# Decoder bias rows as one bf16 product of exact pieces, and a feed-forward that shifts tokens by DMA, in a transformer kernel on one core

## The chip, the cores and the metric

The kernel runs on one core of a Trainium2 chip. The metric is device time in microseconds of one execution of the whole program; lower is better. A core has TensorE (PE; its weight loads are listed apart as PEld), VectorE (DVE), ScalarE (ACT), GpSimd (POOL) and SyncE (SP, which issues the DMAs here). Each works off its own instruction list in order and waits on semaphores. SBUF is the on-chip memory, PSUM the banks that PE writes.

## The reference, cut to what matters

The input x has 128 sequences of 64 tokens of width 128. Four pairs of attention and feed-forward are added to it one after another, against a context of the same shape. Three pieces bear on the change, the "decoder" (`_L3_xattn_ref`) and the feed-forward in each of two layers of `_L3_ffn_ref`:

```python
att = attention_head(inputs, inputs, inputs, Wk1, Wq1, Wv1, use_mask=True)
norm = layer_norm(att + inputs, gamma, beta)
att2 = attention_head(context_sequence, context_sequence, att, Wk2, Wq2, Wv2, use_mask=False)
norm2 = layer_norm(att2 + norm, gamma, beta)
h = jax.nn.leaky_relu(norm2 @ W1 + b1, negative_slope=LEAKY_ALPHA)
ff = h @ W2 + b2
norm3 = layer_norm(ff + norm2, gamma, beta)
return jax.nn.relu(norm3)
...
h = shift_token(x)
mu = h.mean(-1, keepdims=True)
var = h.var(-1, keepdims=True)
h = (h - mu) / jnp.sqrt(var + 1e-05) * lg + lb
h = h @ w1 + b1
a, g = jnp.split(h, 2, axis=-1)
h = a * jax.nn.gelu(g, approximate=False)
x = x + h @ w2 + b2
```

`shift_token` takes the right half of the columns from the token before, and zeros for a sequence's first token.

## The kernel before, in words

The 8192 tokens lie as 64 tiles of 128 tokens in two SBUF tensors X and Y, and are worked in 16 groups of four tiles (512 tokens). The stages run one behind another, with a barrier between them: three small attentions, the decoder (`decoder_layer`, L1012), and twice a local attention (`window_attention`) and a gated feed-forward (`gated_ffn`, L1801). All products are f32, unless a tile's name says bf.

**Decoder.** One block prepares products of weights and constants on PE and DVE. The main block is written as an order by hand: on every engine a function `step(n)` is unrolled for n = 0 to 22 (GROUPS + 7 steps), and in step n each line works on the group n, n-1, ... that it names. A group goes through: normalisation 0 of X into h, its transpose xT (T0), q1 = m1 xT (Q1), scores with a causal mask by query (`scores`, for the maxima on DVE) and once more by key (`scores_by_key`, with the maxima subtracted by a product), exponentials on ACT, and `attend` (L1344), which takes two sets of eight products: probabilities with a column of ones, which gives the sums, and probabilities with the values v1. DVE scales by the reciprocals (att). Attention 2 does the same with att as query (AT, aT) and k2, v2 from the context cg, loaded by SP two groups ahead. POOL adds the residual and scales by gamma; DVE adds attention 2; normalisation 2, transpose T2, hidden W1, and W2 with three parts (bias row, linear part, hidden part). Normalisation 3, gamma and beta on POOL, relu and addition to X on DVE, and normalisation 4 of X into Y for the next stage. A normalisation k is statistics and moments on DVE, `rstd` on POOL (two small operations), an offset on DVE and four ACT operations. `bias_rows` (L1359) multiplies the identity by a bias that stands in all partitions, 512 columns in f32; it is used for V2 (beta) and W2. Eight PSUM banks are shared out by name:

```python
V2, T2, K2, S1, V1, AV2, W2, S2 = (PS[:, b, :] for b in range(8))
W1, T0, Q1, AT, AV1 = T2, K2, K2, S1, V1
```

**Feed-forward.** Four groups are open at once, in pairs; `run_halves` (L256) interleaves the first half of one pair (shift, normalisation, transpose) with the second half of the other in the order `ORDER`, in a loop on the device. The shift of the right half is a product with a matrix (`gf_shift`) and an ACT copy, the left half a POOL copy, both into hs. The second half goes over three chunks of the hidden width (128, 128 and 85 rows): two products of 512 columns, gelu on ACT, addition of the bias and product of the halves on DVE (uT); then w2 by columns, an ACT copy with the bias (yT), four transposes back to tokens and the addition on DVE. In the last layer a second DVE operation adds X, and SP stores xo.

Of the kernel before, what the change touches and what calls it, by code (L numbers as in the profile page):

```python
# [53 lines left out]
for _l in range(2):  # L54
    COLUMNS += [f"F3_{_l}_lg", f"F3_{_l}_lb", f"F3_{_l}_b2"] + [f"F3_{_l}_b1{_k}" for _k in range(2 * NHC)]
# [26 lines left out]
def transformer_program(nc, x, ctxT, mask1, mask2, weights, out):  # L82
    ctx = ExitStack()
    with ctx:
# [927 lines left out]
        def decoder_layer():  # L1012
# [7 lines left out]
                "mp", "mm", "T0", "xT", "q1p", "q1", "v1p", "v1", "s1", "mx1", "t1", "e1", "av1", "rc1", "at", "aTp", "aT",  # L1020
# [20 lines left out]
            with ExitStack() as c:  # L1041
# [5 lines left out]
                ones = sb("ones", [P, 1])  # L1047
# [3 lines left out]
                v1 = [sb(f"v1{l}", [P, T, D]) for l in lanes]  # L1051
# [5 lines left out]
                v2 = [sb(f"v2{l}", [P, T, D]) for l in lanes]  # L1057
# [10 lines left out]
                V2, T2, K2, S1, V1, AV2, W2, S2 = (PS[:, b, :] for b in range(8))  # L1068
                W1, T0, Q1, AT, AV1 = T2, K2, K2, S1, V1
# [7 lines left out]
                with nc.Block() as block:  # L1077
# [9 lines left out]
                    def _(dve):  # L1087
                        nc.vector.memset(ones[:, :], 1.0)
# [993 lines left out]
```

## Time and profile before

| | us |
|---|---|
| median of 3 runs (lowest to highest) | 3244.59 (3243.31 to 3245.75) |
| the profiled execution | 3243.62 |
| its span in the profile | 3241.8 |
| PE / DVE / ACT / POOL busy over the span | 77% / 74% / 50% / 50% |
| decoder, from the first preparing product to the first load of the next stage | 1410.9 to 1747.5 |
| feed-forward of layer 0, from its first load to the next stage's | 2320.8 to 2490.4 |
| feed-forward of layer 1, from its first load | 3066.1 to the end |

Busy time counts matmuls by modelled ends, and matmuls are pipelined: the time that one takes of its engine is read from start to start of what follows. A row of the timeline gives start and length in us, the engine, the line, the operation, what it writes and reads, and in brackets the idle time of that engine before it with what ended it. "x16" counts hardware instructions; an f32 product is two of them.

### The profile page before, as it was taken

How to read it: one execution, taken by the hardware profiler on the slowest of the kernel's cores; microseconds unless marked ns; L12 is line 12 of the kernel's file. 1: busy time of each engine (PE TensorE's matmuls, PEld its weight loads, DVE VectorE, ACT ScalarE, POOL GpSimd, SP SyncE). 2: the span in 40 equal slices, each digit the busy share in tenths (PEclk: the TensorE clock that was granted, in tenths of full speed). 3: DMA queues.
4: the chain of work that ended last, by engine and by line, in shares of the span. 5: the costliest groups of instructions: out<-in, count | busy, mean ns of one | idle time of the engine just before them, and what ended most of it. 6: DMA issues, size and time to landing. Idle time of an engine off the chain costs nothing. (4 is left out here: it accounts for less than half of the span.)

```text
span 3241.8 us, 75581 instructions
## 1 busy us (share of the span) xinstructions
PE 2502.2 (77%) x29047; PEld 1699.1 (52%) x29047; DVE 2410.8 (74%) x5041; ACT 1616.2 (50%) x2712; POOL 1629.8 (50%) x1354
## 2 busy tenths in 40 slices
PE   3555547666665877779994899999797799999798
PEld 2444435444443555556662566666543466666543
DVE  5999978999996999835543778888454788888455
ACT  3555536444442666636663455555342455555443
POOL 3555535544433666635653666666211566666311
PEclk9877768888876998879997999999898899999999
DMA  3000000000000000000000000000000000000001
GB/s 100 11 10 10 8 11 26 11 15 10 11 1 18 12 14 10 5 17 15 18 8 18 1 2 0 0 0 2 9 0 17 1 2 0 0 0 1 9 20 32
DMA packets 31442, 36.70 MB, mean 11 GB/s; under 512 B 10368, under 2 KB 19968, under 8 KB 31104
## 3 DMA queue, kind: packets, MB, share of 16 engines
q1 hardware_dynamic: 31232, 33.80, 3.6%
q8 instruction: 144, 2.36, 0.3%
q14 instruction: 66, 0.54, 0.1%
HBM read 29.60 MB, written 4.19 MB: 10 GB/s over the span
## 5 line engine op out<-in xcount | busy, mean ns | idle before, releaser
L569 POOL TENSOR_TENSOR A_pr<-A_pr,A_rec 128x2048 f32<-128x2048 f32 x96 | 347.4, 3619 | 543.2 <-DVE A_rec L723 543.2
L863 PE MATMUL PS<-ident,A_pr 128*128 128x128 f32 x1536 | 283.3, 346 | 233.1 <-POOL A_pr L569 214.7
L863 PEld LDWEIGHTS PS<-ident,A_pr 128*128 128x128 f32 x1536 | 239.6, 182 | 249.4 <-POOL A_pr L569 231.7
L815 ACT ACTIVATE A_pr<-A_pr 128x2048 f32<-128x2048 f32 x96 | 183.6, 1912 | 329.2 <-DVE A_pr L680 328.5
L1547 POOL TENSOR_TENSOR wa_qk<-wa_qk,wa_tb 128x1024 f32<-128x1024 f32 x128 | 302.2, 2361 | 49.6 <-DVE wa_tb L1618 49.2
L1542 POOL TENSOR_TENSOR wa_qk<-wa_qk,wa_y 128x1024 f32<-128x1024 f32 x128 | 243.6, 1903 | 160.3 <-DVE wa_y L1570 160.3
L1721 PE MATMUL PS<-wa_wqkv,hT 128*128 128x512 f32 x512 | 263.2, 639 | 69.7 <-ACT hT L1665 35.6
L1531 POOL TENSOR_TENSOR h<-h,wa_rden 128x512 f32<-128x512 f32 x128 | 133.5, 1043 | 223.4 <-DVE wa_rden L1604 223.4
L678 DVE TENSOR_REDUCE A_mx<-PS 128x32 f32<-128x2048 f32 x96 | 216.7, 2257 | 32.9 <-PE PS L916 32.0
L721 DVE TENSOR_REDUCE A_sums<-A_pr 128x32 f32<-128x2048 f32 x96 | 218.4, 2275 | 6.0 <-ACT A_pr L815 5.8
L680 DVE TENSOR_TENSOR A_pr<-PS,A_mx 128x2048 f32<-128x2048 f32 x96 | 220.0, 2291 | 3.3
L1613 DVE TENSOR_TENSOR wa_qk<-PS,wa_own_tab 128x1024 f32<-128x1024 f32 x128 | 156.7, 1224 | 83.8 <-ACT wa_sq L1643 80.2
L1643 ACT ACTIVATE wa_sq<-PS 128x1024 f32<-128x1024 f32 x128 | 131.0, 1023 | 125.9 <-PE PS L1721 119.6
L750 ACT ACTIVATE A_pT<-PS 128x2048 f32<-128x2048 f32 x96 | 180.1, 1877 | 20.6 <-PE PS L863 19.9
L1953 PE MATMUL PS<-hT,gf_w 128*128 128x512 f32 (+1 forms) x384 | 177.4, 608 | 2.3 <-DVE gf_uT L1877 2.3
L1721 PEld LDWEIGHTS PS<-wa_wqkv,hT 128*128 128x128 f32 x512 | 94.4, 201 | 155.8 <-issue 124.1
L1657 ACT ACTIVATE wa_oT<-PS 128x256 f32<-128x256 f32 x256 | 84.3, 381 | 173.5 <-PE PS L1749 173.5
L1762 PE MATMUL PS<-wa_wo,wa_oT 128*128 128x128 f32 x1024 | 146.8, 286 | 29.8 <-ACT wa_va L1647 28.0
L1688 PEld LDWEIGHTS PS<-wa_qkT 64*64 64x64 f32 x4096 | 130.9, 136 | 74.0 <-issue 74.0
L211 DVE TENSOR_SCALAR h<-X,mv,rstd 128x128 f32<-128x128 f32 (+1 forms) x384 | 144.2, 438 | 31.6 <-POOL rstd L205 31.4
L218 PE MATMUL PS<-ident,h 128*128 128x128 f32 x576 | 98.2, 297 | 80.2 <-DVE h L211 56.5
L1647 ACT ACTIVATE wa_va<-PS 128x512 f32<-128x512 f32 x128 | 76.4, 597 | 162.7 <-PE PS L1709 162.7
(269 smaller groups left out, 6267.7 us busy)
## 6 DMA issues: line engine op xcount, KB each, us to landing
A_cg<-ctx_t SPq DMA_DIRECT2D x48, 256.0 KB, 2.7
dl_cg<-ctx_t SPq DMA_DIRECT2D x16, 256.0 KB, 2.7
y_rows<-gf_xo SPq DMA_DIRECT2D x16, 256.0 KB, 2.3
A_mraw<-mask_batch SPq DMA_DIRECT2D x16, 128.0 KB, 2.2
early<-weights SPq DMA_DIRECT2D x1, 1860.0 KB, 18.7
wa_wqkv<-weights SPq DMA_DIRECT2D x2, 768.0 KB, 4.2
gf_w<-weights SPq DMA_DIRECT2D x2, 341.0 KB, 3.0
early<-weights SPq DMA_DIRECT2D x1, 530.0 KB, 4.0
```

Of the source, the lines that this page charges most:

```text
L569: nc.gpsimd.tensor_tensor(q, q, rec[n % 2][:, :].unsqueeze(2).to_broadcast([P, 32, SEQ]), ALU.mult).then_inc(sa["pn"], 1)
L678: nc.vector.tensor_reduce(mx[:, :], S, op=ALU.max, axis=AX).then_inc(sa["max"], 1)
L680: nc.vector.tensor_tensor(R, S, mx[:, :].unsqueeze(2).to_broadcast([P, 32, SEQ]), ALU.subtract).then_inc(sa["sub"], 1)
L721: nc.vector.tensor_reduce(sums[:, :], R, op=ALU.add, axis=AX).then_inc(sa["sum"], 1)
L750: nc.scalar.activation(pT[:, :, :, :].rearrange("p t n q -> p (t n q)"), PTP, ACT.Copy).then_inc(sa["pt"], 1)
L815: nc.scalar.activation(pr[n % 2][:, :], pr[n % 2][:, :], ACT.Exp, scale=score_scale).then_inc(sa["exp"], 1)
L863: op = nc.tensor.transpose(PTP[:, c * P:(c + 1) * P], pr[k % 2][:, :].rearrange("p (r t m c) -> p r t m c", r=Q4, t=2, m=2)[:, pair // 2, ...
L1542: nc.gpsimd.tensor_tensor(q, q, r, ALU.mult).then_inc(wa["qkn"], 1)
L1547: nc.gpsimd.tensor_tensor(q, q, tb[k % 2][:, :], ALU.add).then_inc(wa["sum"], 1)
L1613: nc.vector.tensor_tensor(qk[k // T % 2][:, k % T, :].rearrange("p (n d) -> p n d", d=HEAD_DIM), src, heads(own_tab[:, :, :, :]), ALU.mult)
L1721: op = nc.tensor.matmul(QK[:, j * INNER:(j + 1) * INNER], hT[k // T % 2][:, t * P:(t + 1) * P], wqkv[:, j * INNER:(j + 1) * INNER], start= ...
L1953: op = nc.tensor.matmul(wide_banks(l, j)[0:m, :], w1[:, j * HID + at:j * HID + at + m], hT[l][:, :], start=True, stop=True)
```

## The change

**Decoder.** (a) The values v1 and v2 get a 129th column of ones, so `attend` is one set of eight products with 129 columns, the last of which is the sum; the products with a column of ones go. AV1 and AV2 now span two banks each, and the other banks are shared out anew. (b) `bias_rows` multiplies a bf16 matrix of ones by a bf16 tile that holds the bias in three pieces, in the partitions 0, 32 and 64 and zero elsewhere, whose sum is the f32 value. The pieces are made in the preparing block on DVE, for beta and for the bias of W2. (c) Normalisation 4 goes from ACT to DVE (`next_input`), without an offset. (d) The order within a step is new on all engines, and a step fewer is run (0 to 21). PE: K2, attention 1's product of n-1; W2 of n-3; V2 of n; AT of n-1; T0 of n; scores 2 of n-1; Q1 of n; scores by key 2 of n-1; T2 of n-2; scores 1 and V1 of n; attention 2's product of n-1; scores by key 1 of n; W1 of n-2. ACT: normalisation 3 of n-4; exponentials 1 of n-1; hidden of n-3; v2, k2 of n-1; normalisation 0 of n; aT of n-1; xT of n; normalisation 2 of n-2; q1 of n; exponentials 2 of n-1; n2T of n-2; normalisation 1 of n-1; v1 of n. POOL: rstd 0 of n; rstd 4 of n-5; residual of n-1; rstd 2 of n-2; gamma and beta of n-4; rstd 1 of n-1; rstd 3 of n-3; gamma of n-1. SP waits for K2 besides V2 before it loads a context again.

**Feed-forward.** (e) The shift is three DMAs a group from Y to hs on SP, issued three groups ahead: the left half of all tokens, and the right half of tokens 0 to 62 of each sequence into 1 to 63; the rows that stay zero are set once. (f) w2 is multiplied token by token (weights are tiles of uT, the moving operand is w2), so the result needs no transposes; its bias is a further row of w2 against a row of ones in uT. (g) Normalisation goes from DVE to ACT, with an offset on DVE. (h) Groups go one by one through `run_steps`, two a loop pass; hidden chunks alternate between two pairs of banks. (i) In the last layer POOL adds X to Y beforehand, and DVE adds once.

```diff
-V2, T2, K2, S1, V1, AV2, W2, S2 = (PS[:, b, :] for b in range(8))
-W1, T0, Q1, AT, AV1 = T2, K2, K2, S1, V1
+V2, W2, S1, _, S2, _, K2, T2 = (PS[:, b, :] for b in range(8))
+T0, Q1, AT, V1, W1 = S1, S1, S2, K2, T2
+AV1, AV2 = (PS[:, b:b + 2, :].rearrange("p b (x c) -> p (b x) c", x=2) for b in (2, 4))
...
-nc.vector.memset(ones[:, :], 1.0)
+nc.vector.memset(ones_bf[:, :], 1.0)
+for l in lanes:
+    for v in (v1[l], v2[l]):
+        nc.vector.memset(v[:, :, D:D + 1], 1.0)
...
+done = 0
+for src, rows3 in ((w["beta"], beta3), (b2r[:, :], b23)):
+    if done:
+        dve.wait_ge(dl["piece"], done)
+    nc.vector.tensor_copy(rest[:, :], src).then_inc(dl["piece"], 1)
+    done += 1
+    for k in range(3):
+        dve.wait_ge(dl["piece"], done)
+        nc.vector.tensor_copy(part[:, :], rest[:, :]).then_inc(dl["piece"], 1)
+        dve.wait_ge(dl["piece"], done + 1)
+        nc.vector.tensor_copy(rows3[32 * k:32 * k + 1, :], part[32 * k:32 * k + 1, :])
+        nc.vector.tensor_tensor(rest[:, :], rest[:, :], part[:, :], ALU.subtract
+                                ).then_inc(dl["piece"], 1)
+        done += 2
...
+def next_input(g):
+    l = g % 2
+    dve.wait_ge(norms[4]["rstd"], g + 1)
+    for t in range(T):
+        op = nc.vector.tensor_scalar(row(Y, g, t), row(X, g, t), mvt[4][l][:, t, 0:1],
+                                     rst[4][l][:, t:t + 1], ALU.subtract, ALU.mult)
+    op.then_inc(norms[4]["norm"], 1)
...
-def attend(a, g, bank, out_bank, pT, v):
+def attend(a, g, out_rows, pT, v):
     for t, half, s in sequences():
-        nc.tensor.matmul(bank[half, t:t + 1], pT[g % 2][half, t, :], ones[half, :],
-                         start=(t == 0), stop=True, skip_group_check=True)
-    for t, half, s in sequences():
-        op = nc.tensor.matmul(by_tile(out_bank)[half, t, :], pT[g % 2][half, t, :], v[g % 2][half, t, :],
-                              start=(t == 0), stop=True, skip_group_check=True)
+        op = nc.tensor.matmul(out_rows[half, t, 0:D + 1], pT[g % 2][half, t, :], v[g % 2][half, t, :],
+                              start=(t % 2 == 0), stop=True, skip_group_check=True)
...
-nc.tensor.matmul(by_tile(bank), ident[:, :], all_tiles(rows_), start=True, stop=False,
+nc.tensor.matmul(by_tile(bank), ones_bf[:, :], all_tiles(rows_), start=True, stop=False,
...
+for l in lanes:
+    op = nc.gpsimd.memset(uT[l][NHC - 1][64:P, :], 1.0)
+    for row in (0, SEQ):
+        op = nc.gpsimd.memset(hs[l][row:row + 1, :, D // 2:D], 0.0)
...
+def pair(m, k):
+    return 2 * ((m + k) % 2)
...
+if group_exists(i, m + 3):
+    l = (m + 3) % 2
+    if group_exists(i, m + 1):
+        hold(sp, "sp", ln["norm"], gv(i, m + 1))
+    y, right = group_rows(Y, i, m + 3), slice(D // 2, D)
+    sp.dma_start(hs[l][:, :, 0:D // 2], y[:, :, 0:D // 2]).then_inc(shifted[l], 16)
+    for b in range(2):
+        rows = slice(SEQ * b, SEQ * (b + 1) - 1)
+        sp.dma_start(hs[l][rows.start + 1:rows.stop + 1, :, right], y[rows, :, right]
+                     ).then_inc(shifted[l], 16)
...
+def step(i, m):
+    if group_exists(i, m):
+        unit(i, m, 0)
+    if group_exists(i, m + 2):
+        hold(dve, "dve", shifted[m % 2], 48 * i + 48 * (m // 2 + 2))
+        ln_stats(dve, gv(i, m + 2), m % 2, lambda t: hs[m % 2][:, t, :])
+    if group_exists(i, m):
+        unit(i, m, 1)
+    if group_exists(i, m - 1):
+        l = (m - 1) % 2
+        if last:
+            hold(dve, "dve", stored[l], 16 * i + 16 * ((m - 1) // 2 + 1))
+            hold(dve, "dve", gf["xy"], gv(i, m - 1))
+        hold(dve, "dve", gf["w2"], gv(i, m - 1))
+        dst = xo[l][:, :, :] if last else group_rows(Y, i, m - 1)
+        nc.vector.tensor_tensor(dst, OUT[l].rearrange("p (t c) -> p t c", t=T),
+                                group_rows(Y, i, m - 1), ALU.add).then_inc(gf["add"], 1)
+    if group_exists(i, m + 2):
+        l = m % 2
+        hold(dve, "dve", ln["rstd"], gv(i, m + 2))
+        nc.vector.scalar_tensor_tensor(nb[l][:, :], mv[l][:, :, 0], -1.0, rstd[l][:, :],
+                                       ALU.mult, ALU.mult).then_inc(gf["nb"], 1)
+    if group_exists(i, m):
+        unit(i, m, 2)
...
+def step(i, m):
+    if group_exists(i, m):
+        gate(i, m, 0)
+        gate(i, m, 1)
+    if group_exists(i, m + 1):
+        act.wait_ge(gf["hTp"], gv(i, m + 1))
+        nc.scalar.activation(hT[(m + 1) % 2][:, :], HT, ACT.Identity,
+                             scale=column(pre + "lg"), bias=column(pre + "lb")
+                             ).then_inc(gf["hT"], 1)
+    if group_exists(i, m):
+        gate(i, m, 2)
+    if group_exists(i, m + 2):
+        l = m % 2
+        act.wait_ge(gf["nb"], gv(i, m + 2))
+        for t in range(T):
+            op = nc.scalar.activation(h[l][:, t, :], hs[l][:, t, :], ACT.Identity,
+                                      scale=rstd[l][:, t:t + 1], bias=nb[l][:, t:t + 1])
+        op.then_inc(ln["norm"], 1)
...
+def hidden(i, m, k):
+    at, n = HID_CHUNKS[k]
+    if not isinstance(i, int) or chunk(i, m, k) > 2:
+        pe.wait_ge(gf["u"], chunk(i, m, k - 2))
+    for j in range(2):
+        op = nc.tensor.matmul(PS[0:n, pair(m, k) + j, :], w1[:, j * HID + at:j * HID + at + n],
+                              hT[m % 2][:, :], start=True, stop=True)
+    op.then_inc(gf["ag"], 1)
+def step(i, m):
+    if group_exists(i, m):
+        hold(pe, "pe", gf["hT"], gv(i, m))
+        hidden(i, m, 0)
+        hidden(i, m, 1)
+    if group_exists(i, m + 1):
+        pe.wait_ge(ln["norm"], gv(i, m + 1))
+        transposes(HT, h[(m + 1) % 2]).then_inc(gf["hTp"], 1)
+    if group_exists(i, m - 1):
+        l = (m - 1) % 2
+        if group_exists(i, m - 3):
+            hold(pe, "pe", gf["add"], gv(i, m - 3))
+        hold(pe, "pe", gf["u"], chunk(i, m - 1, NHC - 1))
+        for t in range(T):
+            for k, (_, n) in enumerate(HID_CHUNKS):
+                n += k == NHC - 1
+                op = nc.tensor.matmul(OUT[l][:, t * P:(t + 1) * P],
+                                      uT[l][k][0:n, t * P:(t + 1) * P], w2[0:n, k, :],
+                                      start=(k == 0), stop=(k == NHC - 1))
+        op.then_inc(gf["w2"], 1)
+    if group_exists(i, m):
+        hidden(i, m, 2)
...
+w2[HID_CHUNKS[-1][1], NHC - 1] = i["L3_ffn_b2"][l]
```

PE in a steady step of the decoder, from the product Q1 to the values of attention 1, before (`dl_m1` is Q1's weight, `dl_pT2x` the probabilities of attention 2, `dl_ones` the column of ones):

```order
L1432 MATMUL PS<-hT1,dl_m1 128x512
L1346 MATMUL PS<-dl_ones,dl_pT20 64x1 x8
L1349 MATMUL PS<-dl_v20,dl_pT20 64x128 x8
L1320 MATMUL PS<-causal_bf,ident_bf 128x256
L1324 MATMUL PS<-hT1,dl_q11 64x64 x8
L1381 MATMUL PS<-dl_cg0,dl_m2 128x512
L1355 MATMUL PS<-early,hT1 128x128 x4
L1332 MATMUL PS<-dl_causalT,ident_bf 128x256
L1336 MATMUL PS<-dl_q11,hT1 64x64 x8
L1339 MATMUL PS<-ident,dl_nmx11 64x64 x8
L1346 MATMUL PS<-dl_ones,dl_pT11 64x1 x8
L1349 MATMUL PS<-dl_v11,dl_pT11 64x128 x8
```

The same stretch after, from the scores of attention 1 to its values:

```order
L1369 MATMUL PS<-causal_bf,ident_bf 128x256
L1373 MATMUL PS<-hT0,dl_q10 64x64 x8
L1401 MATMUL PS<-early,hT0 128x128 x4
L1395 MATMUL PS<-dl_v21,dl_pT21 64x129 x8
L1381 MATMUL PS<-dl_causalT,ident_bf 128x256
L1385 MATMUL PS<-dl_q10,hT0 64x64 x8
L1388 MATMUL PS<-ident,dl_nmx10 64x64 x8
L1474 MATMUL PS<-dl_n2T0,early 128x512
L1414 MATMUL PS<-dl_cg0,dl_m2 128x512
L1395 MATMUL PS<-dl_v10,dl_pT10 64x129 x8
```

Between the scores by key of attention 1 (L1388) and the product that needs their exponentials (L1395) there now stand W1 and K2, where nothing stood; the products with ones are gone.

DVE in the same steady step, from the scaled attention (`dl_att`) on, before and after:

```order
L1224 TENSOR_TENSOR dl_att0<-PS,dl_rc10 128x512
L1171 SCALAR_TENSOR_TENSOR dl_nbt21<-dl_mvt21,dl_rst21 128x4
L1159 BN_STATS dl_stt10<-dl_n10 128x6 x4
L1165 BN_AGGR dl_mvt10<-dl_stt10 128x2 x4
L1176 TENSOR_REDUCE dl_nmx20<-PS 128x4
```

```order
L1217 TENSOR_TENSOR dl_att0<-PS,dl_rc10 128x512
L1197 BN_AGGR dl_mvt21<-dl_stt21 128x2 x4
L1238 TENSOR_SCALAR Y<-X,dl_mvt40,dl_rst40 128x128 x4
L1191 BN_STATS dl_stt10<-dl_n10 128x6 x4
L1203 SCALAR_TENSOR_TENSOR dl_nbt21<-dl_mvt21,dl_rst21 128x4
L1197 BN_AGGR dl_mvt10<-dl_stt10 128x2 x4
L1208 TENSOR_REDUCE dl_nmx20<-PS 128x4
```

The moments of normalisation 2 and the moved normalisation 4 (L1238) now stand between the scaled attention and the statistics that wait for POOL's residual.

PE in the feed-forward before, from the products with w2 (`gf_uT` to the left of `gf_w`) to the hidden chunks of the next pair (`L1953`):

```order
L1959 MATMUL PS<-gf_uT,gf_w 128x512 x6
L1940 REGISTER_ALU
L218 MATMUL PS<-ident,h 128x128 x4
...
L1965 MATMUL PS<-ident,gf_yT 128x128 x8
L1953 MATMUL PS<-hT,gf_w 128x512 x8
L1953 MATMUL PS<-hT,gf_w 85x512 x4
```

and after, the first two groups:

```order
L218 MATMUL PS<-ident,h 128x128 x4
L2000 MATMUL PS<-hT,gf_w 128x512 x4
L218 MATMUL PS<-ident,h 128x128 x4
L2000 MATMUL PS<-hT,gf_w 85x512 x2
L2000 MATMUL PS<-hT,gf_w 128x512 x4
L218 MATMUL PS<-ident,h 128x128 x4
L2020 MATMUL PS<-gf_w,gf_uT 128x128 x12
```

The shift products and the transposes back (L1965) are gone, and w2 is twelve products of 128 columns a group.

## Rows read from the trace of the kernel before

**Rows 1.** The page, busy us, share of the span and instructions of each engine.
```profile
PE 2502.2 (77%) x29047; PEld 1699.1 (52%) x29047; DVE 2410.8 (74%) x5041; ACT 1616.2 (50%) x2712; POOL 1629.8 (50%) x1354
```

**Rows 2.** Windows: stretch, its length, busy per engine; steady decoder, steady feed-forward of layer 0.
```profile
core 0: us, PE busy (x) PEld busy (x) DVE busy (x) ACT busy (x) POOL busy (x), PEclk, DMA share, GB/s
...
1500.00:1600.00 100.00, 91.54 (x1152) 67.52 (x1148) 51.02 (x292) 70.71 (x166) 60.41 (x76) 1.00 0.06 17
...
2354.00:2470.00 116.00, 111.95 (x336) 51.68 (x335) 62.50 (x192) 47.52 (x74) 19.17 (x36) 1.00 0.00 0
```

**Rows 3.** Timeline of PE, a decoder step; last two rows local attention: start, length.
```profile
1560.37 0.63 PE L218 MATMUL PS<-ident,h 128*128 128x128 f32 x4
...
1565.55 1.12 PE L1360 MATMUL PS<-dl_b2r,ident 128*128 128x512 f32 x2
1566.51 1.05 PE L1355 MATMUL PS<-dl_lin,dl_n2T 128*128 128x128 f32 x8
1567.40 1.06 PE L1355 MATMUL PS<-dl_w2r,dl_hd 128*128 128x128 f32 x8
...
1569.25 0.63 PE L1346 MATMUL PS<-dl_ones,dl_pT 64*64 64x1 f32 x16
1569.74 1.07 PE L1349 MATMUL PS<-dl_v,dl_pT 64*64 64x128 f32 x16
1579.00 0.63 PE L218 MATMUL PS<-ident,h 128*128 128x128 f32 x4
...
2002.79 0.38 PE L1680 MATMUL PS<-causal_bf,ident_bf 128*128 128x512 bf16 x1
2003.09 1.15 PE L1688 MATMUL PS<-wa_qkT 64*64 64x64 f32 x32
```

**Rows 4.** Timeline, the decoder's preparation, first product and end.
```profile
1412.95 0.29 DVE L1091 COPY dl_m<-PS 128x128 f32<-128x128 f32 x1 [1.86 <-PE PS L1083]
...
1417.29 2.07 PE L1381 MATMUL PS<-dl_cg,dl_m 128*128 128x512 f32 x2 [4.37 <-DMA dl_cg<-ctx_t]
...
1744.46 0.16 DVE L1171 SCALAR_TENSOR_TENSOR dl_nbt<-dl_mvt,dl_rst 128x4 f32<-128x4 f32 x1 [1.48 <-POOL dl_rst L1116]
1744.66 1.65 ACT L1260 ACTIVATE Y<-X,dl_nbt,dl_rst 128x128 f32<-128x128 f32 x4 [0.28 <-DVE dl_nbt L1171]
```

**Rows 5.** Groups of instructions in the decoder: busy us, mean ns, idle before.
```profile
L1116 POOL TENSOR_TENSOR dl_rst<-dl_vet,mhalf 128x4 f32<-128x4 f32 x75 | 75.7, 1009 | 6.2
...
L1138 POOL TENSOR_TENSOR dl_n<-dl_att,h 128x512 f32<-128x512 f32 x16 | 20.3, 1267 | 24.1 <-DVE dl_att L1224 24.1
...
L1113 POOL TENSOR_SCALAR dl_vet<-dl_mvt 128x4 f32<-128x4 f32 x75 | 15.2, 203 | 65.0 <-DVE dl_mvt L1165 62.9
```

**Rows 6.** Line L1432, the product Q1: ns shortest/median/longest, first and last start.
```profile
L1432 PEld LDWEIGHTS PS<-hT,dl_m x32: 186/192/192, 1423.6 to 1698.7; 128*128 128x128 f32 x32
```

**Rows 7.** Timeline of the feed-forward, layer 0, one pair of groups.
```profile
2353.27 0.66 PE L218 MATMUL PS<-ident,h 128*128 128x128 f32 x4 [0.69 <-DVE h L211]
...
2354.64 10.89 PE L1953 MATMUL PS<-hT,gf_w 128*128 128x512 f32 x24
...
2356.56 0.69 ACT L1920 ACTIVATE gf_gl<-PS,columns 128x512 f32<-128x512 f32 x1 [1.81 <-PE PS L1953]
...
2357.39 0.75 DVE L1877 SCALAR_TENSOR_TENSOR gf_uT<-PS,columns,gf_gl 128x512 f32<-128x512 f32 x1 [1.48 <-ACT gf_gl L1920]
2358.20 0.30 PEld L1953 LDWEIGHTS PS<-hT,gf_w 128*128 128x128 f32 x2 [0.79 <-DVE gf_uT L1877]
...
2366.23 5.32 PE L1959 MATMUL PS<-gf_uT,gf_w 128*128 128x512 f32 x12
...
2372.67 0.66 PE L218 MATMUL PS<-ident,h 128*128 128x128 f32 x4 [0.68 <-DVE h L211]
```

**Rows 8.** The page, DMA issues: count, KB each, median us from issue to landing.
```profile
A_mraw<-mask_batch SPq DMA_DIRECT2D x16, 128.0 KB, 2.2
```

**Rows 9.** Timeline of POOL and DVE near the decoder's end.
```profile
1721.83 1.26 POOL L1144 TENSOR_TENSOR dl_n<-dl_n,early 128x512 f32<-128x512 f32 x1
1721.90 1.22 DVE L1171 SCALAR_TENSOR_TENSOR dl_nbt<-dl_mvt,dl_rst 128x4 f32<-128x4 f32 x1 [1.18 <-POOL dl_rst L1116]
```

More of the change, by code:

```diff
@@ L1149, in step @@
[L1149 to L1152 removed]
+                            if live(n - 1):
+                                scaled(n - 1)
+                        for n in range(GROUPS + 6):
                             step(n)
@@ L1304, in step @@
                             if live(n):
-                                copy("q1p", "q1", n, q1[n % 2][:, :], Q1)
-                        for n in range(GROUPS + 7):
+                                values(1, n, v1, V1)
+                        for n in range(GROUPS + 6):
                             step(n)
@@ L1894, in _, with unit @@
-                        for lane in gf_lane:
-                            dve.sem_inc(lane, 1)
-                        run_halves(dve, ORDER, first, second)
+                        def unit(i, m, k):
+                            n = HID_CHUNKS[k][1]
+                            hold(dve, "dve", gf["gl"], chunk(i, m, k))
+                            nc.vector.scalar_tensor_tensor(uT[m % 2][k][0:n, :], PS[0:n, pair(m, k), :],
+                                                           column(pre + "b1", k)[0:n], gl[(m + k) % 2][0:n, :],
+                                                           ALU.add, ALU.mult).then_inc(gf["u"], 1)
@@ L1927, in _, with gate, step @@
-                        run_halves(act, ORDER, first, second)
+                        def gate(i, m, k):
+                            n = HID_CHUNKS[k][1]
+                            act.wait_ge(gf["ag"], chunk(i, m, k))
+                            nc.scalar.activation(gl[(m + k) % 2][0:n, :], PS[0:n, pair(m, k) + 1, :], ACT.Gelu,
+                                                 bias=column(pre + "b1", NHC + k)[0:n]).then_inc(gf["gl"], 1)
+                        def step(i, m):
+                            if group_exists(i, m):
[8 more added lines that the diff above has]
+                                gate(i, m, 2)
+                            if group_exists(i, m + 2):
+                                l = m % 2
[4 more added lines that the diff above has]
+                                op.then_inc(ln["norm"], 1)
@@ L1971, in transformer_program @@
+                        run_steps(pe, 2, step)
         stages = [
```

479 lines of the change are left out of this document (197 added, 282 removed).

## The prediction, made before the changed kernel ran

> **What bounds the kernel now.** I read the page first: over the whole span PE is busy 77% and DVE 74% [rows 1], so no single engine bounds the program, and each stage has to be read alone. Then the windows by stage: the change touches the decoder and the two feed-forward stages and nothing else. In the steady decoder PE is busy 91.5 of 100 us, ACT 71, POOL 60 and DVE 51, at a granted clock of 1.00, the 2.4 GHz level [rows 2]; in the steady feed-forward PE is busy 112 of 116 us, again at 1.00 [rows 2]. Both are bound by PE. So what counts is, first, how much PE work the change takes out, and second, whether the new order feeds PE as well as the old one did. Last I read the timeline of one decoder step and of one feed-forward pair.
>
> A decoder step is the distance from one transpose of h to the next, 1579.00 - 1560.37 = 18.63 us [rows 3]. At 91.5% PE works 17.05 us of it and idles 1.58. The other engines work, at the shares above, ACT 13.2, POOL 11.3, DVE 9.5 us a step.
>
> **The decoder, part by part.** *Sums of the probabilities.* The eight products with a column of ones take 1569.74 - 1569.25 = 0.49 us [rows 3], twice a step: 0.98 us. They go; the sum is now a 129th column of the product behind them, for which I add nothing (one column in 129).
>
> *Bias rows.* An f32 product of 512 columns takes 1566.51 - 1565.55 = 0.96 us [rows 3], twice a step. The local attention has a bf16 product of the same form, 512 columns with a broadcast operand: 2003.09 - 2002.79 = 0.30 us [rows 3]. Gain 2 x 0.66 = 1.32 us.
>
> *Order.* PE is left with 17.05 - 0.98 - 1.32 = 14.75 us. I walked the new order with the durations of the rows. Score and value products of attention 1 now stand one step ahead of the attention that uses them, W2 one step after W1, so nearly every wait has another engine's result ready: the exponentials of attention 1 are done about 1 us before PE wants them, the maxima of attention 2 about 0.4. One wait is late: the scores of attention 2 need aT, which ACT copies only after the transposes just ahead, some 0.2 us. I take a step of **15.0 us**. ACT gives its fifth normalisation (four tiles, 1.65 us [rows 4]) to DVE, so ACT falls to some 11.5 and DVE rises to some 10.5 us; POOL keeps 11.3. All have cover under 15.
>
> *The ring.* The chain that leads from one step into the next must also fit: scaled attention, residual 1.27 on POOL, then POOL's turn in its order (rstd 0.20 + 1.01 and gaps, 1.4; gamma and beta 2 x 1.27; rstd 1.4) [rows 5], offset 0.2, normalisation 1.65, one copy, normalisation 1.65, exponentials, product of attention 1.0, reciprocal and scaling. The copy, exponentials, reciprocal and scaling I put at 2.5 together. Sum 13.6: below 15.0, by 1.4 only.
>
> *Count.* First to last Q1 product is 1698.7 - 1423.6 = 275.1 us for 15 steps now [rows 6]. After: 4.9 for what follows Q1 in step 0, 11.4 for step 1 (no W2, T2, W1), 12.9 for step 2 (no W2), 12 x 15.0, and 7.2 to Q1 in step 15: 216.4. Gain 58.7.
>
> *Ahead and behind.* The split of two bias vectors into three bf16 pieces is 20 small DVE operations in a row; such a copy takes 0.29 [rows 4], less where the next doesn't depend on it: +5.3 us (4.4 to 6), and nothing hides it, since the main block starts behind it. Within the block the product K2, 2.07 us cold [rows 4], leaves the front: -2. From the last Q1 to the end 47.6 us pass now (1698.7 [rows 6] to 1744.66 + 1.65 [rows 4]); the tail is one long chain through all engines and stays one, a step shorter: -2. **Decoder -57 us.**
>
> **The feed-forward.** A pair of groups takes 2372.67 - 2353.27 = 19.40 us [rows 7]. Out go the shift product and its copy (the shift is a DMA now), the copy of the result with its bias on ACT and the transposes back (bias is a row of ones times a row of w2; the product is made by token at once), and the interleaving of pairs. PE then has per pair 24 passes of 512 columns for the hidden chunks at 0.43 (twelve of this form take 5.32 in [rows 7]) = 10.3; 24 products of 128x128 at 0.89 / 4 = 0.222 (1567.40 - 1566.51 [rows 3]) = 5.3, where 12 passes took 5.2; transposes 1.0. Sum 16.6.
>
> Does it stay fed? A chunk's way is product, gelu, unit, and only then the next product in the same banks: 2354.64, 2356.56, 2357.39, 2358.20 [rows 7], 3.56 us. The tightest place in the new order is hidden 2 of a group, hidden 0 of the next, then hidden 1 in the banks of the first: two chunks cover 2 x 1.72 = 3.44. So 0.1 to 0.2 us a group is lost, and a pair takes 17.0: -2.4, times 8 = -19.2. Given back: +2.6 at the end, where the last group's product stands alone, and +1.7 at the start, where a DMA (2.2 us [rows 8]) and three issues replace one product; one load less, -0.4. That is -15.3 for layer 0. Layer 1 also loses the second DVE addition at its end: -16. **Feed-forward -31 us.**
>
> *The shift's DMAs.* Each group needs three, in runs of 256 B. The rows have that form: the mask, 128 KB in runs of 256 B, lands in 2.2 us [rows 8]. Three of them with their issue take some 4 us; a slot is free when its group has been normalised and is wanted again a group later, about 10 us. SP has nothing else queued but the stores. So I cost them at nothing; if the cover were gone, each group would show it.
>
> **Sum.** The profiled execution took 3243.6 us, 1.0 below the median of the runs shown. -57 - 31 = -88: 3156 us.
>
> **A rule against it.** Two DVE offsets at 1721.90 took 1.22 us together while POOL's multiplication ran from 1721.83 to 1723.09 [rows 9]; at 1744.46 one alone took 0.16 [rows 4]. So a small DVE operation can wait out a POOL operation. The Trainium skill (SBUF — State Buffer, Who interferes with whom) states why: DVE and GpSimd share a port pair under an exclusive lock, taken by a DVE instruction with two SBUF inputs and also by a `tensor_scalar` in a two-port mode. By that rule the trace agrees for offsets; whether it holds for the normalisation that moves to DVE, a `tensor_scalar` that stands just where POOL adds the residual, no row here shows.
>
> **The rivals.** (1) *The ring binds.* If the moved normalisation holds up the residual by its 1.1 us, and offset 1 and the output rows each wait out a POOL operation (0.7 and 0.6), the ring is 13.6 + 2.4 = 16.0, plus small handoffs: 16.3 in place of 15.0. Twelve steps and the tail: +17, 3173 us. For it: [rows 9], and a margin of 1.4 only. Against: offset 1 isn't what norm 1 waits for last in my walk, and POOL's own work is 11.3. (2) *The feed-forward isn't fed.* Gate 0 of a group stands on ACT behind the four-tile normalisation of another; if hidden chunks lose 0.6 us a group more, 2 x 16 x 0.6 = +19: 3175 us. (3) *The order is better than my walk:* no stall at all, and PE work a little below my count, 14.5 a step and 16.6 a pair: 12 x 0.5 + 16 x 0.4 = 12 less, 3144 us. (4) *Slower: the shift binds.* Place: hs in both feed-forward stages. Issue 1.2, landing, statistics 1.3, rstd 1.4, offset 0.2, normalisation 1.65 and waits make a loop over the two slots of some 6 us plus the landing, for two groups. It binds from 11 us of landing, and the kernel is slower than before from 17 us on, where a pair takes 23 us and 16 pairs give back the decoder's 57. At 20 us of landing a pair takes 26, 16 x 6.6 = 106 us over now: 3243.6 - 57 + 106 = 3293 us. Against it stands 2.2 us in the same form. The Trainium skill (DMA: Bandwidth & Descriptors, Specifications) speaks for it: line rate wants 512 B and more, smaller pieces are read, modified and written. By that rule 256 B should be dear; the row at 256 B does not show it, but its data comes from HBM and not from SBUF.
>
> **How the numbers follow.** Forecast 0.60 (its own range 3143 to 3167), ring 0.20, feed-forward starved 0.09, better order 0.08, shift slower 0.03. The range takes in the first four, with the bounds of the split and some 5 us for what I rounded on either side: 3138 to 3181. About 0.2% (6 us) is what a measurement of this kernel can tell from no change. Faster 0.96, same 0.01, slower 0.03.
>
> **What would show it.** Right: a PE step of about 15 us in the decoder with no idle group above 0.4 us a step, bias products near 0.3 us, some 17 us a pair in the feed-forward, and the decoder's preparation 5 us longer. Wrong: PE idle on exponentials of attention 1 (the ring), PE weight loads waiting for the units (feed-forward), or DVE statistics waiting for the shift's DMA.

## The result, and the profile after

The change takes 3149.74 us (median of 4 runs, 3145.98 to 3151.63) where the kernel before takes 3243.95 (4 runs): ratio 0.9707, 95% interval 0.9691 to 0.9724, 94 us faster. The forecast was 3156. The profiled execution took 3151.51 us with a span of 3149.7, against 3243.62 and 3241.8 before.

The page's first part of the changed kernel, which answers to [rows 1]:

```profile
PE 2430.9 (77%) x28887; PEld 1699.9 (54%) x28887; DVE 2401.5 (76%) x5003; ACT 1600.5 (51%) x2708; POOL 1622.0 (51%) x1350
```

PE works 71 us less and its share stays 77%. Laid against the boundaries of the stages (first product of the decoder's preparation, first load of each later stage), the 92.1 us of span went here:

| Stage | Before, us | After, us | Difference | Forecast |
|---|---|---|---|---|
| up to the decoder (not changed) | 1410.9 | 1401.6 | -9.3 | 0 |
| decoder | 336.6 | 282.9 | -53.7 | -57 |
| local attention, layer 0 (not changed) | 573.3 | 574.3 | +1.0 | 0 |
| feed-forward, layer 0 | 169.6 | 156.2 | -13.4 | -15.3 |
| local attention, layer 1 (not changed) | 575.3 | 574.3 | -1.0 | 0 |
| feed-forward, layer 1 | 176.1 | 160.4 | -15.7 | -16 |

The parts that were forecast give 82.8 of the 88. The first row was not forecast at all; experiments 1, 2, 5 and 10 are about it. The time alone does not tell the forecast of 3156 from its third rival, the better order, at 3144: it lies halfway between them. The length of a step and of a pair, below, has to tell them apart.

Busy time by engine in the steady decoder and the steady feed-forward of layer 0 (columns as in [rows 2], which it answers to):

```profile
core 0: us, PE busy (x) PEld busy (x) DVE busy (x) ACT busy (x) POOL busy (x), PEclk, DMA share, GB/s
1500.00:1600.00 100.00, 97.61 (x1235) 74.96 (x1233) 80.44 (x396) 76.49 (x176) 71.83 (x96) 1.00 0.06 18
2290.00:2400.00 110.00, 110.00 (x520) 66.83 (x519) 52.31 (x160) 53.99 (x104) 14.43 (x24) 1.00 0.12 26
```

PE is busy 97.6 of 100 us in the decoder and without a gap in the feed-forward. DVE went from 51 to 80, more than the moved normalisation explains.

The timeline of PE over one step, answering to [rows 3] (in brackets the idle time ahead and what ended it):

```profile
1546.28 0.69 PE L1373 MATMUL PS<-dl_k,hT 128*64 128x64 f32 x16 [0.34 <-ACT hT L1296]
...
1555.67 1.10 PE L1395 MATMUL PS<-dl_v,dl_pT 64*64 64x129 f32 x16
1556.71 0.39 PE L1406 MATMUL PS<-dl_b,dl_ones 128*128 128x512 bf16 x1
1556.94 1.05 PE L1401 MATMUL PS<-dl_lin,dl_n2T 128*128 128x128 f32 x8
...
1561.21 0.69 PE L1373 MATMUL PS<-dl_k,hT 128*64 128x64 f32 x16 [0.34 <-ACT hT L1296]
```

A step is 1561.21 - 1546.28 = 14.93 us. The bias product goes from start to next start in 0.23 us (1556.71 to 1556.94, 0.96 before), the product with the 129th column in 1.04 (1555.67 to 1556.71), and the only idle time of PE in the step is 0.34 us, for ACT's copy of the transposes.

The lock, on DVE and POOL in the same step, and at the decoder's end where POOL is idle beside the last row:

```profile
1557.82 1.27 POOL L1149 TENSOR_TENSOR dl_n<-dl_att,h 128x512 f32<-128x512 f32 x1 [1.78 <-DVE dl_att L1217]
1557.94 2.00 DVE L1238 TENSOR_SCALAR Y<-X,dl_mvt,dl_rst 128x128 f32<-128x128 f32 x4
...
1560.32 1.09 POOL L1160 TENSOR_TENSOR dl_n<-dl_n,early 128x512 f32<-128x512 f32 x1
1560.64 0.79 DVE L1203 SCALAR_TENSOR_TENSOR dl_nbt<-dl_mvt,dl_rst 128x4 f32<-128x4 f32 x1
...
1682.19 1.12 DVE L1238 TENSOR_SCALAR Y<-X,dl_mvt,dl_rst 128x128 f32<-128x128 f32 x4 [1.42 <-POOL dl_rst L1144]
```

The first of the four instructions by itself:

```profile
1557.94 1.23 DVE L1238 TENSOR_SCALAR Y<-X,dl_mvt,dl_rst 128x128 f32<-128x128 f32 x1
```

The four instructions of the moved normalisation take 2.00 us beside POOL's residual and 1.12 alone. The delay is all in the first: it takes 1.23 us and ends at 1559.17, 0.08 us behind POOL's residual (1557.82 + 1.27 = 1559.09). An offset of 0.15 us takes 0.79. POOL's residual takes the 1.27 us of [rows 5], so here DVE pays and POOL does not.

The preparation, the first and the last operation of the split and what stands behind it (answering to [rows 4]):

```profile
1404.74 0.23 DVE L1115 COPY dl_rest<-early 128x128 f32<-128x128 f32 x1
...
1409.44 0.29 DVE L1122 TENSOR_TENSOR dl_rest<-dl_rest,dl_part 128x128 f32<-128x128 f32 x1
1410.21 0.81 SPq L1134 DMA_DIRECT2D dl_cg<-ctx_t  x2
```

The split lasts 1404.74 to 1409.73, 5.0 us.

The feed-forward of layer 0: its start, then one group (answering to [rows 7]):

```profile
2258.78 0.80 SPq L128 DMA_DIRECT2D gf_w<-weights  x2
...
2262.59 0.73 SPq L1897 DMA_DIRECT2D gf_hs<-Y  x1
2263.37 1.91 SPq L1900 DMA_DIRECT2D gf_hs<-Y  x2
...
2266.95 0.87 DVE L194 BATCH_NORM_STATS2 st<-gf_hs 128x6 f32<-128x128 f32 x4 [9.10 <-DMA gf_hs<-Y]
...
2273.97 5.66 PE L2000 MATMUL PS<-hT,gf_w 128*128 128x512 f32 x8 [0.96 <-ACT hT L1978]
...
2292.76 0.68 SPq L1897 DMA_DIRECT2D gf_hs<-Y  x1
...
2302.25 0.60 PE L218 MATMUL PS<-ident,h 128*128 128x128 f32 x4
2302.40 0.86 DVE L194 BATCH_NORM_STATS2 st<-gf_hs 128x6 f32<-128x128 f32 x4
2302.68 2.84 PE L2020 MATMUL PS<-gf_w,gf_uT 128*128 128x128 f32 x24
...
2305.36 5.53 PE L2000 MATMUL PS<-hT,gf_w 128*85 128x512 f32 x12
...
2308.91 0.30 PEld L2000 LDWEIGHTS PS<-hT,gf_w 128*128 128x128 f32 x2 [0.78 <-DVE gf_uT L1933]
...
2310.73 0.60 PE L218 MATMUL PS<-ident,h 128*128 128x128 f32 x4
```

A group takes 2310.73 - 2302.25 = 8.48 us, a pair 16.96 where [rows 7] have 19.40. At the start the first shift is issued at 2262.59, 3.81 us behind the load, and its statistics begin 4.36 us later.

### The profile page after: what moved, and what is told of

Its sections match the earlier page's. It is cut to its first block and busy times, and to the rows that moved or that the text cites. A ratio compares the mean times of both kernels' runs of the same rounds, so it can differ in the third digit from the quotient of the medians.

```text
span 3149.7 us, 75554 instructions
## 1 busy us (share of the span) xinstructions
PE 2430.9 (77%) x28887; PEld 1699.9 (54%) x28887; DVE 2401.5 (76%) x5003; ACT 1600.5 (51%) x2708; POOL 1622.0 (51%) x1350
## 5 line engine op out<-in xcount | busy, mean ns | idle before, releaser
L750 ACT ACTIVATE A_pT<-PS 128x2048 f32<-128x2048 f32 x96 | 180.2, 1877 | 20.4 <-PE PS L863 19.5
```

Source lines behind the costliest of these rows:

```text
L750: nc.scalar.activation(pT[:, :, :, :].rearrange("p t n q -> p (t n q)"), PTP, ACT.Copy).then_inc(sa["pt"], 1)
```

## The experiments

Times stand beside those of the kernel before on the same chip (medians 3242.8 to 3244.8). Where one run is given, its profile is the evidence and not its time. Numbers are those of the runs' order.

**1 and 2: each half alone.** The first takes the new `decoder_layer` into the kernel before, the second the new `gated_ffn`, its columns and its layout:

```diff
 # 1: kernel before
-def decoder_layer(): <before>
+def decoder_layer(): <after>
 # 2: kernel after
-def decoder_layer(): <after>
+def decoder_layer(): <before>
```

> The new decoder with the feed-forward of before. Theory: the parts add. The decoder's stretch keeps the 53.7 us it gained in the profile of the change, so 3243.6 - 53.7 = 3190 us (3186 to 3194), with a decoder step of 14.9 us. Open is where the 9.3 us come from by which the unchanged stages ahead of the decoder ended earlier: if they come with the decoder's part of the change, 3181 us, and the decoder starts near 1401.6; if with the feed-forward's part, or from run to run, 3190 and a start near 1411. Rival: the decoder gains only together with the feed-forward (no mechanism known): neither.

> The old decoder with the new feed-forward. Theory: the parts add, 3243.6 - 13.4 - 15.7 = 3214.5 us (3211 to 3218), a group of the feed-forward every 8.49 us. If the 9.3 us of the unchanged stages come with this part: 3205 us, with the decoder starting near 1401.6 and not near 1411.

Measured: the decoder alone 3187.54 us (ratio 0.9827, 0.9811 to 0.9843), the feed-forward alone 3202.89 (0.9874, 0.9858 to 0.9891). That is 56.1 and 40.8 under the kernel before, together 97 where the whole change has 94: the parts add. The feed-forward's own two stretches gain 13.2 and 15.2 us in its profile; the rest of its 41 lies ahead of the decoder, which starts at 1397.4 there and at 1409.0 with the decoder alone. So the 9 us belong to the feed-forward's edit, in stages that it does not touch.

**3 and 4: order and PE work apart.**

```diff
 # 3: kernel after
-nc.tensor.matmul(by_tile(bank), ones_bf[:, :], all_tiles(rows_), ...
+nc.tensor.matmul(by_tile(bank), ident[:, :], all_tiles(rows_), ...
+nc.tensor.matmul(out_rows[half, t, D:D + 1], pT[g % 2][half, t, :], ones[half, :], ...
 # 4: kernel of experiment 2, old order
+(split into bf16 pieces)
-bias_rows(W2, b2r)
+bias_rows(W2, b23)
```

> The change with the f32 bias rows and the separate sums products put back, so only the order of the decoder's steps stays (and the split is gone). Theory (PE binds the new order): 1.32 + 0.98 us more PE work a step, a step of 14.93 + 2.3 = 17.2 us (against 18.63 of before, so the order alone is worth 1.4 us a step); in the time some 14 x 2.3 = 32 us more, less 5 of the split: 3177 us. Rival (the chain through the other engines binds at 14.9): the step stays at 14.9 to 15.5 and the time at 3145 to 3155.

> The old decoder order with the bf16 bias rows (split included), and the new feed-forward. Theory (PE bound the old order but for its 1.6 us of stalls): a step of 18.63 - 1.32 = 17.3 us, 15 x 1.32 = 20 less and 5 of the split given back: 15 us under the run of the feed-forward alone. Rival (the old order's stalls grow by what PE saves, since a chain through the other engines sets its step): the step stays near 18.6 and the time is 5 us over that run.

Measured: 3182.01 and 3197.63 us (one run each). PE in a step of experiment 3, two Q1 products and the one wait:

```profile
1561.93 1.13 PE L1431 MATMUL PS<-hT,dl_m 128*128 128x512 f32 x2
...
1578.55 0.69 PE L1352 MATMUL PS<-dl_k,hT 128*64 128x64 f32 x16 [0.34 <-ACT hT L1275]
1579.16 1.12 PE L1431 MATMUL PS<-hT,dl_m 128*128 128x512 f32 x2
```

The step is 17.23 us: the 2.30 us of work that came back all show, with the same 0.34 us of idle time. PE binds the decoder's new order. By their rows some 0.9 of the 2.30 are the sums and 1.4 the bias rows (0.97 and 0.87 us from start to next start there, 0.23 and 0.22 in the change). Experiment 4 has a step of 17.89 us, between the two theories; its waits for ACT's normalised `h`:

```profile
1553.86 0.63 PE L218 MATMUL PS<-ident,h 128*128 128x128 f32 x4 [0.88 <-ACT h L1281]
...
1555.40 0.63 PE L218 MATMUL PS<-ident,h 128*128 128x128 f32 x4 [0.47 <-ACT h L1281]
...
1571.76 0.63 PE L218 MATMUL PS<-ident,h 128*128 128x128 f32 x4 [0.88 <-ACT h L1281]
```

The wait of 0.88 us is new; the one of 0.47 stood before too. From start to next start the two bias products take 0.96 and 0.97 us in experiment 2 and 0.23 each here, so 1.47 us are saved and not the 1.32 of the forecast. Of these 0.74 reach the step, and the rest goes into the new wait. The new order, with its banks and with normalisation 4 on DVE, is worth 18.63 - 17.23 = 1.40 us with the dear products, and in it the cheaper bias rows and sums together pay in full; no run has the cheap bias rows alone in it.

**6: the normalisation back on ACT.**

```diff
-next_input(n - 5)                 # DVE
+offset(4, n - 5)                  # DVE
+normalise(4, n - 5, ...)          # ACT, behind normalise(0, n)
```

> The change with normalisation 4 back on ACT (behind normalisation 0) and not on DVE. Theory (PE binds, and nothing else is near): the step stays at 14.93 us, DVE loses 2.0 us a step and ACT gains 1.65; the time is 3150 within 4. Rival (the lock of POOL and DVE costs the step something): a step under 14.9. Rival (ACT is then late with the copy of the transposes): PE's idle time at that copy grows from 0.34 to 0.5 or more, and the step with it.

Measured: 3155.79 us (one run), a step of 15.13. PE's one wait:

```profile
1563.20 0.69 PE L1367 MATMUL PS<-dl_k,hT 128*64 128x64 f32 x16 [0.55 <-ACT hT L1288]
```

The second rival holds: ACT comes 0.2 us later to the copy, and PE with it. From the first to the last Q1 it takes 221.8 us in place of 219.6, so the move to DVE, lock included, is worth 2.3 us there. The whole decoder takes 286.7 in place of 282.9, but the rest of that lies behind the last Q1, where five profiles of one and the same decoder (the change and experiments 1, 5, 9 and 10) take between 48.0 and 50.1 us.

**7 and 8: how much margin is left.**

```diff
 residual(n - 1)
+pool.wait_ge(dl["pad"], n)        # once (7), twice (8)
+nc.gpsimd.tensor_tensor(pad[:, :, :], pad[:, :, :], pad[:, :, :], ALU.add)
```

> The change with one more POOL operation a step, an addition of a 128x512 tile to itself, right behind the residual, so inside the chain that leads from one step into the next (some 1.1 to 1.3 us). Theory by the sum of the prediction (that chain takes 13.6 us of 15): no change, 14.93 us a step. Theory by the trace of the change (ACT comes to normalisation 1 only 1.1 us after its offset is there, and PE to the product of attention 1 a further 1.4 us after the exponentials): no change either. Rival (that chain already sets the step): 16.1 us a step and some 15 us more.

> The same with two such operations a step, 2.2 to 2.5 us. Theory by the sum of the prediction (margin 1.4): 0.8 to 1.1 us a step more, 10 to 15 us in all. Theory by the trace of the change (margin 1.1 and 1.4 one behind the other, 2.5): 14.9 to 15.1 us a step. Rival (the chain sets the step): 17.3 us a step and some 30 us more.

Measured: 3156.12 and 3171.87 us (one run each), steps of 15.19 and 16.31; the added operation takes 1.04 us. Experiment 7, DVE and the weight loads of PE:

```profile
1573.90 2.74 DVE L1242 TENSOR_SCALAR Y<-X,dl_mvt,dl_rst 128x128 f32<-128x128 f32 x4
...
1579.04 0.55 PEld L1389 LDWEIGHTS PS<-hT,dl_k 128*64 128x64 f32 x16 [0.96 <-DVE dl_nmx L1212]
```

Experiment 8, PE:

```profile
1556.98 0.69 PE L1391 MATMUL PS<-hT,dl_k 128*64 128x64 f32 x16 [1.25 <-DVE dl_nmx L1214]
```

Of the first 1.04 us 0.26 show, of the second all (16.31 - 15.19 = 1.12). The margin is thus 0.8 us, not the 1.4 of the prediction nor the 2.5 that I read from the trace after, and it lies elsewhere than both sums put it: PE waits for the maxima of attention 2, which stand on DVE behind the normalisation (2.00 us in the change, 2.74 with one operation more on POOL) and behind offset 2, both stretched by POOL.

**5 and 10: the unchanged stages.** The new feed-forward needs no column for the last bias, so `COLUMNS` has 22 entries and not 24. It stands first in the tile `early`, so each constant in it begins 8 bytes a partition sooner.

```diff
+COLUMNS += [f"unused{_k}" for _k in range(2)]    # 5; range(6) in 10
```

> The change with two unused entries more in COLUMNS, 24 as before and not 22, so that each constant of the tile early stands where it stood before, 8 bytes a partition further on; nothing else. Theory (the place of the constants sets how fast POOL and DVE operations read them beside another tile): A_xb<-X,early goes back from 0.647 to about 0.74 us, the decoder's gamma and beta operations on POOL from 1.09 to 1.27, the decoder begins near 1410 and the time is some 9 us longer, 3159. Rival (the 9 us are chance, the clock of TensorE or the place of something else): durations stay at 0.647 and 1.09 and the time is 3150 within 4.

> The change with six unused entries in COLUMNS, so the constants of the tile early begin at 112 bytes (with 24 entries at 96, with 22 at 88; the tiles that they are read with begin at multiples of 32). Theory 1 (slow only where both streams stand alike to 32 bytes): fast as at 88, A_xb<-X,early 0.647 us, the decoder's gamma operation 1.09, time 3150. Theory 2 (slow where they stand alike to 16 bytes): as at 96, 0.74, 1.27 and 3157.

Measured: 3157.43 us (4 runs; 0.9739, 0.9722 to 0.9755) and 3155.21 (one run). One POOL addition of the early stages, in the groups by line (busy us, mean ns, idle ahead); before, with 24 columns:

```profile
L563 POOL TENSOR_TENSOR A_xb<-X,early 128x256 f32<-128x256 f32 x96 | 70.7, 736 | 0.0
```

The change, with 22:

```profile
L563 POOL TENSOR_TENSOR A_xb<-X,early 128x256 f32<-128x256 f32 x96 | 62.1, 647 | 0.0
```

Experiment 10, with 28:

```profile
L564 POOL TENSOR_TENSOR A_xb<-X,early 128x256 f32<-128x256 f32 x96 | 70.6, 736 | 0.0
```

Two unused columns put the 736 ns back (experiment 5 has the same row as experiment 10 but for 0.1 us of busy time), the decoder's start to 1409.7, and 7.7 us onto the time (3154.88 to 3159.62 against 3145.98 to 3151.63). POOL's gamma goes from 1.09 to 1.27 us, and the decoder's step stays at 14.93, since POOL does not bind there. At 112 bytes the rows are as slow as at 96: theory 2 holds for the durations. The decoder starts at 1406.2 there, between the others (22 columns: 1397.4 to 1404.5 in ten profiles; 24: 1409.0 to 1410.9 in three); why not nearer 1410 stays open.

**9: the shift in smaller pieces.**

```diff
+for q in range(2):
+    left, right = slice(32 * q, 32 * q + 32), slice(64 + 32 * q, 96 + 32 * q)
     sp.dma_start(hs[l][:, :, left], y[:, :, left])
     ...
```

> The change with each of the three shift DMAs of a group cut into two of half the width, so six a group in runs of 128 bytes, the same bytes. Theory (the shift has cover: in the trace of the change its issue begins 10.1 us ahead of the statistics and all three have landed some 1.7 us behind the last issue): a group stays at 8.49 us; only the two groups at the start of each layer, which nothing covers, come 2.4 us later each, so 3 to 9 us in all, 3153 to 3159. Rival (runs under 512 bytes are dear and the shift is near the bound): a group takes over 9 us, 32 x 0.5 and more, over 3166.

Measured: 3154.93 us (one run). Groups follow each other every 8.49 us as before; the feed-forward stretches grow by 4.1 and 3.1 us, at their starts. SP issues one group's pieces, and DVE's statistics of a group stand without a wait:

```profile
2293.46 0.69 SPq L1899 DMA_DIRECT2D gf_hs<-Y  x1
2294.29 1.74 SPq L1902 DMA_DIRECT2D gf_hs<-Y  x2
2296.17 0.67 SPq L1899 DMA_DIRECT2D gf_hs<-Y  x1
2296.97 1.75 SPq L1902 DMA_DIRECT2D gf_hs<-Y  x2
...
2303.10 0.86 DVE L194 BATCH_NORM_STATS2 st<-gf_hs 128x6 f32<-128x128 f32 x4
```

Twice the transfers at 128 bytes, 5.3 us of issue a group, still fit: the shift does not bind at 128 bytes either.

**11 and 12: the uncovered pieces moved.**

```diff
 # 11
+pieces(dve, w["beta"], beta3, 0)     # ahead of dve.wait_ge(dl["mp"], 1)
+if n == 0:
+    pieces(dve, b2r[:, :], b23, 6)   # main block, behind offset(0, 0)
-load(sp, w1[:, :], pre + "w1")       # to the second block; TensorE waits
+shift(sp, 0, 0, 0)
 # 12, on top of it: TensorE's step
+transposes(AT, att[g % 2])
 bias_rows(V2, beta3)
 by_row(V2, cg[n % 2], w["wv2"], start=False)
-transposes(AT, att[g % 2])
```

> The change with its two uncovered pieces moved under cover. Decoder: the pieces of beta are made while DVE waits for the products of the preparation, those of the other vector inside the main block, in DVE's idle time of step 0. Feed-forward: the first group's shift DMAs are issued before the weights and not behind their landing, and TensorE alone waits for the weights. Theory (both lie on the path in the change): the main block of the decoder begins 4.5 to 5 us sooner, the first statistics of each feed-forward layer 3.5 to 3.9 us sooner, 12.5 us in all: 3137 (3133 to 3141). Rival (the split delays the first step's exponentials, or the weights come late): 0 to 5 us gained, 3145 to 3150.

> The version with the early start, and on TensorE the transposes of the attention moved ahead of the V2 products (two bf16 and f32 groups of 1.4 us), so that ACT copies them while V2 runs and no longer while TensorE waits. Theory (the 0.34 us at this copy are TensorE's only idle time of a step, and the next tight place, the maxima of attention 2 on DVE, has some 0.3 to 0.5 us left): a step of 14.6 to 14.7 us in place of 14.93, 3 to 5 us less than 3137.5: 3132 to 3135. Rival (DVE's maxima bind at once): TensorE then waits for them, the step stays at 14.85 to 14.95 and the time at 3137.

Measured: 3137.53 us (5 runs, 3131.56 to 3140.19; 0.9670, 0.9656 to 0.9683) and 3135.34 (5 runs, 3134.28 to 3141.40; 0.9671, 0.9658 to 0.9685). Experiment 11, the decoder's first statistics, then the first shift of the feed-forward and its statistics:

```profile
1404.31 0.87 DVE L1187 BATCH_NORM_STATS2 dl_stt<-X 128x6 f32<-128x128 f32 x4 [0.53 <-PEq L1093]
...
2252.02 0.73 SPq L1862 DMA_DIRECT2D gf_hs<-Y  x1
...
2256.35 0.87 DVE L194 BATCH_NORM_STATS2 st<-gf_hs 128x6 f32<-128x128 f32 x4 [5.26 <-DMA gf_hs<-Y]
```

The decoder takes 277.7 us (5.2 less, 4.8 of them ahead of the first Q1: 10.5 us in place of 15.3), and the statistics begin 4.33 us behind the stage's first instruction where they began 8.17 behind it: the two feed-forward stretches are 3.5 and 3.8 us shorter. Sum 12.5, measured 12.2: both costs lay on the path. Experiment 12 does in the step what it should:

```profile
1555.02 0.30 PEld L1449 LDWEIGHTS PS<-hT,dl_m 128*128 128x128 f32 x2 [0.21 <-ACT hT L1294]
...
1556.08 0.55 PEld L1383 LDWEIGHTS PS<-hT,dl_k 128*64 128x64 f32 x16 [0.76 <-DVE dl_nmx L1204]
```

What waits now is the load of weights, under a running product; the wait for the maxima, 0.76 us, stood in the change too. No row of PE has idle time, and the step is 14.66 us. The decoder gains only 1.9 us: 13 distances shorter by 0.27 are 3.5, but the two before the steady state take 14.48 and 12.51 us in place of 13.33 and 11.91: there PE waits 1.01 and 1.10 us for `dl_att`, ahead of the moved transposes. Between 11 and 12 the runs overlap, so the gain of 12 is shown in its profile and not in its time. Both beat the change.

## Why the prediction was right

- **PE binds both stages.** Right, and shown for the decoder by experiment 3: 2.30 us of PE work more is 2.30 us of step more. For the feed-forward it rests on PE's 110.00 busy us of 110; no run added work there. The forecast step of 15.0 is 14.93: PE's work is 14.59 where 14.75 was forecast, and the late wait for aT, put at 0.2, is 0.34. The third rival, no stall at all and 14.5 a step, does not hold.
- **Work removed.** 0.98 + 1.32 us were forecast and 2.30 come back in experiment 3. That the sum fits to the last digit is luck: by their rows the terms are some 0.9 and 1.4.
- **Count of steps.** "4.9 ... 11.4 ... 12.9 ... 12 x 15.0, and 7.2" make 216.4 us from the first to the last Q1; the change took 219.6. The first three distances are 13.57, 11.90 and 14.93, 40.4 in place of 36.4, and the steady part gains 12 x 0.07. What is too long is the first distance, at a granted clock of 0.51, the 1.2 GHz level, from 1413 to 1425 us. Experiments 1, 5, 9 and 10 run the same decoder at a granted clock of 1.00 from the first Q1 on, and take this apart. The first two Q1 of the change, then those of experiment 1:

```profile
1416.91 2.07 PE L1449 MATMUL PS<-hT,dl_m 128*128 128x512 f32 x2 [0.69 <-ACT hT L1296]
...
1430.48 0.70 PE L1449 MATMUL PS<-hT,dl_m 128*128 128x512 f32 x1
```

```profile
1424.39 1.12 PE L1449 MATMUL PS<-hT,dl_m 128*128 128x512 f32 x2 [0.69 <-ACT hT L1296]
...
1434.83 1.12 PE L1449 MATMUL PS<-hT,dl_m 128*128 128x512 f32 x2
```

  In all four the first distance is 10.44 us, and first to last Q1 takes 216.4. So the low clock in the first step costs 3.1 us, for which the sum had no term. With the clock up the count is right, but by luck to this digit: the first three distances are 0.9 longer than forecast and the twelve others together 0.8 shorter.
- **Split.** 5.3 forecast, 5.0 in the trace, and on the path (experiment 11). The front gives 2.5 back, forecast 2. Of the tail's -2 the change shows 0.8 and the same decoder elsewhere nothing: behind the last Q1 pass 48.8 us before, 48.0 in the change, and 49.3 to 50.1 in experiments 1, 5, 9 and 10.
- **The ring.** Its conclusion was right (no bind), its size and place were not. "Below 15.0, by 1.4 only" is 0.8 in experiments 7 and 8, and the tight place is the maxima of attention 2, which the prediction's walk had some 0.4 us ahead of PE and the sum of the ring left out. What the sum left out is DVE's time under the lock: 0.88 us at the normalisation and 0.64 at offset 2, which make DVE 12.0 us a step (80.44 at 14.93) and not the 10.5 forecast.
- **The rule against it.** The Trainium skill (SBUF — State Buffer, Who interferes with whom) lets a `tensor_scalar` in a two-port mode contend with GpSimd. By that rule the trace agrees: 2.00 us beside POOL, 1.12 alone, and the first instruction ends 0.08 us behind POOL's. The first rival drew from it that the residual on POOL would be held up; it was not (1.27 us).
- **Feed-forward.** A pair was put at 17.0 and takes 16.96, and its terms hold: from start to start w2 takes 2 x 2.68 us (5.3 forecast), the hidden products 2 x 5.37 (10.3 and the 0.2 to 0.4 lost), the transposes 2 x 0.43 (1.0). The 0.2 us a group over 12 x 0.43 is the wait for the unit that was forecast: PE has no idle row there, but once a group a weight load of the hidden products waits 0.78 us for DVE's `gf_uT` (at 2308.91). The loads at 2307.94 and 2309.45 are three passes apart, 1.51 us where 3 x 0.43 is 1.29. The start was mis-sized: 1.7 - 0.4 forecast, 2.4 measured (15.2 us from the first load to the first hidden product, 2258.78 to 2273.97, and 12.8 before), since a group's three issues take 2.64 us where I had 1.2, and stand behind the weights' landing. With 8 x 2.44 = 19.5 gained, the end then costs 3.7 where 2.6 was forecast.
- **The shift at nothing.** Right in the steady state, by a wide margin (experiment 9). In the change a group's issue begins 9.6 us ahead of its statistics (2292.76 to 2302.40), and issue and landing take 4.36. The Trainium skill (DMA: Bandwidth & Descriptors, Specifications) wants 512 bytes and more for line rate; no stall shows at 256 bytes or at 128.
- **What the sum had no term for.** The 9.3 us ahead of the decoder. Without them the forecast parts give 3243.6 - 82.8 = 3160.8, 5 over the forecast; with them the result is 6 under it. That the total came so near is in part luck: what the decoder and the feed-forward lacked was more than made up by stages that the prediction left alone. How much they give differs from run to run too: against the start at 1410.9 before, 6.4 to 13.5 us over the ten profiles with 22 columns.

## What to carry to other kernels

Cheaper products pay in full only in an order that keeps the engine fed: of 1.47 us saved on the bias rows 0.74 showed in the old order, while in the new one all of the 2.30 us saved on bias rows and sums did. A piece that is hidden in the steady state is paid in full at the start of each stage, so set-up work and first transfers belong into waits that are there anyway: that was worth 12 us here. Where a layout changes, compare the durations of instructions that the change did not touch.

## What the runs showed of the hardware that I had not expected

A POOL addition of two tiles takes 647 or 736 ns by where one operand begins. With constants at 88 bytes behind the beginning of their tile it is 647 (22 columns), at 96 and at 112 it is 736, with only unused columns added between the change and experiments 5 and 10; for 128x512 it is 1.09 against 1.27 us. That the place relative to 16 bytes decides fits the three points and is not shown beyond them. The Trainium skill (SBUF — State Buffer, Specifications) gives lines of 16 bytes with a penalty at each crossing to a new one; that two operands which cross together are slower is my inference from it, and no run moved the other operand. One row does not fit it: the added operation of experiment 7 adds a tile to itself, so both operands begin at the same place, and takes 1.04 us and not 1.27.

Under the lock the multi-instruction normalisation on DVE lost 0.88 us to a POOL operation of 1.27 us, and 1.62 to two in a row (2.74 in experiment 7), while POOL lost nothing.
